# First attention layer: square roots and inverse sums by logarithm and exponential, values by transfers, two score groups issued ahead of the last transposes

## What was changed

The square root becomes a logarithm of the scaled product followed by an exponential of half of it, over the whole packed buffer in one instruction; the product is kept above zero by a maximum in the multiply, and the distances by a maximum on GpSimd. The sums are inverted on ScalarE, as the exponential of the negative logarithm, and no longer on VectorE. All these functions are in one table set, loaded once. The values are put into `Vm` by transfers that SyncE issues, and no longer by ScalarE. TensorE issues score groups 0 and 1 of turn b+2 ahead of the last third of transposes in step b; before, they stood at the beginning of step b+1. At the start the memsets of `causal`, `Qd`, `Vm` move from VectorE to GpSimd, and one wait of VectorE for the distance tables goes.

```diff
@@ first block
             def _(pool):
-                nc.gpsimd.memset(S2[:, 0:P * HALF], -NEG)
-                nc.gpsimd.memset(S2[:, P * HALF:], 0.0)
+                g = nc.gpsimd
+                g.memset(Vm[:], 0.0).then_inc(w_gpsimd, 1)
+                g.memset(S2[:, 0:P * HALF], -NEG)
+                g.memset(S2[:, P * HALF:], 0.0)
+                g.memset(causal[:], 0.0)
+                g.memset(Qd[:], 0.0)
+                pool.wait_ge(w_gpsimd, 1)
+                for u in range(2):
+                    for kb in range(2):
...
+                        g.memset(ones, 1.0)
             def _(dve):
...
-                v.memset(causal[:], 0.0)
-                v.memset(Qd[:], 0.0)
-                st.link(v.memset(Vm[:], 0.0))
-                for u in range(2):
-                    for kb in range(2):
...
-                        last = v.memset(ones, 1.0)
-                st.step(last)
                 dve.wait_ge(loaded, 16)
@@ second block, GpSimd, behind its pipeline
+                    pool.wait_ge(tables_landed, 16)
+                    g.tensor_scalar(tables[:, 0], tables[:, 0], 1e-10, None, ALU.max)
@@ first attention, SyncE
+                    def values(b, u):
+                        sp.wait_ge(pv_ready.sem, pv_ready.done(b, before=2))
+                        for kb in range(2):
+                            at = kb * H * P
+                            mine = Vm[:, u, at:at + H * (P + DK)].rearrange("p (h s) -> p h s", h=H)[:, :, 0:DK]
+                            sp.dma_start(mine, V[:, bass.ds(b * TT + kb, 1), :]
+                                         .rearrange("p t (h d) -> p (t h) d", h=H)).then_inc(v_landed[u], 16)
+                    for u in range(2):
+                        queries(u, u)
+                    with sp.Fori(1, B // 2) as i:
                         for u in range(2):
+                            queries(2 * i + u, u)
+                            values(2 * i + u - 2, u)
+                    for u in range(2):
+                        values(B - 2 + u, u)
@@ TensorE
                     def weighted_values(b, u):
-                        pe.wait_ge(v_ready.sem, v_ready.done(b))
+                        pe.wait_ge(v_landed[u], 16 * (b - u) + 32)
...
                     def step(b, u, there):
-                        if there(1):
-                            scores(b + 1, 1 - u, range(0, 2))
                         if there(-2):
                             weighted_values(b - 2, u)
...
                         if there(-2):
                             projection(b - 2, u)
+                        if there(2):
+                            scores(b + 2, u, range(0, 2))
                         if there(-1):
                             transposes(b - 1, 1 - u, (2,))
@@ ScalarE
-                            last = a.activation(at, at, ACT.Sqrt, scale=scale[:, u, k:k + 1])
-                        last.then_inc(root_ready.sem, 1)
+                            last = a.activation(at, at, ACT.Ln, scale=scale[:, u, k:k + 1])
+                        last.then_inc(log_ready.sem, 1)
 
                     def effects(b, u):
+                        act.wait_ge(log_ready.sem, log_ready.done(b))
+                        a.activation(Y[:, u], Y[:, u], ACT.Exp, scale=0.5).then_inc(root_ready.sem, 1)
                         act.wait_ge(root_ready.sem, root_ready.done(b))
                         for part in PARTS:
                             a.activation(Y[:, u, part], Y[:, u, part], ACT.Exp, scale=-1.0).then_inc(te_ready.sem, 1)
+
+                    def inverse_sums(b, u):
+                        act.wait_ge(pv_ready.sem, pv_ready.done(b))
+                        act.wait_ge(o_ready.sem, o_ready.done(b, before=2))
+                        a.activation(inv[:, u], psum[D:2 * D, 6 + u, 0:ROWS], ACT.Ln).then_inc(log_steps, 1)
+                        act.wait_ge(log_steps, b + 1)
+                        a.activation(inv[:, u], inv[:, u], ACT.Exp, scale=-1.0).then_inc(inv_ready.sem, 1)
...
-                    def values(b, u):
-                        act.wait_ge(pv_ready.sem, pv_ready.done(b, before=2))
-                        for kb in range(2):
...
-                            last = a.activation(mine, V[:, bass.ds(b * TT + kb, 1), :]
-                                                .rearrange("p t (h d) -> p (t h) d", h=H), ACT.Copy)
-                        last.then_inc(v_ready.sem, 1)
...
                             exponentials(b + 1, 1 - u)
+                        if there(-2):
+                            inverse_sums(b - 2, u)
                         if there(-1):
                             shifted_exponentials(b - 1, 1 - u)
                         if there(0):
                             effects(b, u)
                         if there(-1):
-                            values(b - 1, 1 - u)
                             probabilities(b - 1, 1 - u)
                     act.wait_ge(prepared, 3)
+                    a.preload_act_table_set("natural_log_exp_and_others")
@@ VectorE
-                    dve.wait_ge(tables_landed, 16)
...
-                        v.tensor_tensor(Y[:, u], Y[:, u], distance, ALU.mult).then_inc(y_ready1.sem, 1)
+                        v.scalar_tensor_tensor(Y[:, u], Y[:, u], 1e-20, distance, ALU.max, ALU.mult).then_inc(y_ready1.sem, 1)
...
                     def heads_outputs(b, u):
-                        st = Steps(dve, out_steps, 1, b)
-                        dve.wait_ge(pv_ready.sem, pv_ready.done(b))
+                        dve.wait_ge(inv_ready.sem, inv_ready.done(b))
                         dve.wait_ge(y_done.sem, y_done.done(b, before=2))
-                        st.link(v.reciprocal(inv[:, u], psum[D:2 * D, 6 + u, 0:ROWS]))
-
                         v.tensor_tensor(oT[0:D, u, 1:], psum[0:D, 6 + u, 1:ROWS], inv[:, u, 1:], ALU.mult).then_inc(o_ready.sem, 1)
-                        st.end()
```

More of the change, by code:

```diff
@@ L26 @@
 STEPS_TO_FILL = 2
-STEPS_TO_ABS = 19
+STEPS_TO_ABS = 17
 NEG = -1e30
@@ L239, in build @@
         tables_landed = sem("tables_landed")
-        w_vector, w_scalar, w_tensor = sem("w_vector"), sem("w_scalar"), sem("w_tensor")
+        w_vector, w_scalar, w_tensor, w_gpsimd = sem("w_vector"), sem("w_scalar"), sem("w_tensor"), sem("w_gpsimd")
         with nc.Block() as block:
@@ L247, in _ @@
             def _(pool):
-                nc.gpsimd.memset(S2[:, 0:P * HALF], -NEG)
-                nc.gpsimd.memset(S2[:, P * HALF:], 0.0)
+                g = nc.gpsimd
[8 more added lines that the diff above has]
+                        at = kb * H * P
+                        ones = Vm[:, u, at + D:at + D + H * (P + DK)].rearrange("p (h s) -> p h s", h=H)[:, :, 0:DK]
+                        g.memset(ones, 1.0)
             @block.vector
@@ L257, in _ @@
                 assert st.n == STEPS_TO_FILL
-                v.memset(causal[:], 0.0)
-                v.memset(Qd[:], 0.0)
-                st.link(v.memset(Vm[:], 0.0))
-                for u in range(2):
-                    for kb in range(2):
-                        at = kb * H * P
-                        ones = Vm[:, u, at + D:at + D + H * (P + DK)].rearrange("p (h s) -> p h s", h=H)[:, :, 0:DK]
-                        last = v.memset(ones, 1.0)
-                st.step(last)
                 dve.wait_ge(loaded, 16)
@@ L618, in build @@
             q_landed = [sem(f"q_landed{u}") for u in range(2)]
+            v_landed = [sem(f"v_landed{u}") for u in range(2)]
             NB = len(BANKS)
@@ L622, in build @@
             prepared = sem("prepared")
-            v_ready, y_ready1 = Signal("vm_ready"), Signal("dist_ready")
+            y_ready1 = Signal("dist_ready")
             s_ready, top_ready = Signal("s_ready", NB), Signal("top_ready", NB)
-            e_ready, root_ready, te_ready, y_used = Signal("e_ready"), Signal("root_ready"), Signal("te_ready", 2), Signal("effects_used")
+            e_ready, log_ready, root_ready, te_ready, y_used = Signal("e_ready"), Signal("log_ready"), Signal("root_ready"), Signal("te_ready", 2), Signal("effects_used")
             s2_ready, s2_short, t_ready, p_ready = Signal("s2_ready"), Signal("s2_short"), Signal("t_ready", 3), Signal("p_ready", 3)
-            pv_ready, o_ready, y_done, h_added = Signal("pv_ready"), Signal("o_ready"), Signal("proj_ready"), Signal("h_added")
-            scale_steps, shift_steps, out_steps = sem("attn_scale_steps"), sem("attn_shift_steps"), sem("attn_out_steps")
+            pv_ready, inv_ready, o_ready, y_done, h_added = Signal("pv_ready"), Signal("inv_ready"), Signal("o_ready"), Signal("proj_ready"), Signal("h_added")
+            scale_steps, shift_steps, log_steps = sem("attn_scale_steps"), sem("attn_shift_steps"), sem("attn_log_steps")
             AHEAD, BEHIND = 2, 2
@@ L633, in _ @@
                 def _(sp):
-                    open_signals(sp, [v_ready, y_ready1, s_ready, top_ready, e_ready, root_ready,
```

(26 more changed lines are left out.)

## The program it belongs to

```python
scores = einsum('bhqd,bhkd->bhqk', q, k) / sqrt(dk)
p_ = softmax(where(mask, scores, -1e32)) * mask
distcum, disttotal = cumsum(p_, -1), p_.sum(-1, keepdims=True)
dist = sqrt(clip((disttotal - distcum) * |i - j|, 0))
total_effect = clip(exp(dist * gamma), 1e-5, 1e5)
p = softmax(where(mask, scores * total_effect, -1e32))
out = einsum('bhqk,bhkd->bhqd', p, v) @ out_w.T + out_b
```

## Baseline

| what | value |
| --- | --- |
| profiled execution: time; span | 1101.46 us; 1099.5 us |
| VectorE busy over the span | 861.6 us (78%) |
| ScalarE busy over the span | 579.6 us (53%) |
| TensorE busy over the span | 833.6 us (76%) |
| 192 to 300 us (first attention): VectorE, ScalarE, TensorE busy of 108.0 | 98.41, 99.80, 82.98 us |
| 400 to 480 us (first attention): VectorE, ScalarE, TensorE busy of 80.0 | 75.84, 72.54, 63.83 us |
| 200 to 480 us, ScalarE: idle before the copies of transposed values, on TensorE | 15.0 us |
| 200 to 480 us, VectorE: idle before the masked scores, on TensorE | 9.1 us |
| start: TensorE's first matmul, released by the load of the weights | 4.81 us |
| start: VectorE's last instruction of the first block begins | 15.40 us |
| start: first memsets of S2 on GpSimd, 1024 and 2048 columns | 0.95 and 1.81 us |
| start: memsets of Qd (4096 columns) and Vm (4352 columns) on VectorE | 3.47 and 3.69 us |

### Profiler output for the unedited kernel

How to read it: one execution, slowest core, us unless ns; L and a number is a source line. 1 busy time by engine, 2 the same in 40 slices (tenths; PEclk the granted TensorE clock), 3 DMA queues, 4 the chain that set the end, 5 groups by cost and what they waited for, 6 DMA issues and landing times. The chain is left out here.

```text
span 1099.5 us, 19359 instructions
## 1 busy us (share of the span) xinstructions
PE 833.6 (76%) x5743; PEld 675.2 (61%) x5743; DVE 861.6 (78%) x2897; ACT 579.6 (53%) x1260; POOL 110.0 (10%) x86
## 2 busy tenths in 40 slices
PE   5877942778887787777539899988577777589897
PEld 2666632667776776667316777778355555366775
DVE  5777747899999999996457888887398888577774
ACT  1233336998999999987113333333143333255653
POOL 1111000000000000000001112111053334000000
PEclk9788876787887778777759999999698889588988
DMA  1003000000000000000000000000000000000000
GB/s 44 25 19 124 41 8 3 4 6 3 2 2 4 3 2 2 2 1 1 1 0 1 1 0 0 0 0 1 0 1 0 0 0 2 1 1 0 0 0 40
DMA packets 20331, 9.52 MB, mean 9 GB/s; under 512 B 17728, under 2 KB 19776, under 8 KB 19904
## 3 DMA queue, kind: packets, MB, share of 16 engines
q1 hardware_dynamic: 20288, 8.99, 3.1%
HBM read 6.89 MB, written 1.05 MB: 7 GB/s over the span
## 5 line engine op out<-in xcount | busy, mean ns | idle before, releaser
L656 PE MATMUL psum<-QK,Qd 128*128 (+12 forms) x512 | 100.4, 353 | 44.9 <-DVE top L805 35.1
L668 PE MATMUL psum<-W,S 128*128 128x128 f32 x384 | 83.1, 388 | 61.0 <-DVE S L842 31.4
L656 PEld LDWEIGHTS psum<-QK,Qd 128*128 128x128 f32 x512 | 92.5, 230 | 57.3 <-DVE top L805 41.5
L668 PEld LDWEIGHTS psum<-W,S 128*128 128x128 f32 x384 | 66.3, 201 | 70.5 <-issue 32.1
L218 PE MATMUL psum<-fill_x,fill_w 128*128 128x512 bf16 x225 | 87.8, 467 | 17.7 <-PEq L177 8.9
L683 PE MATMUL psum<-PT,Vm 128*128 128x128 f32 (+1 forms) x512 | 91.4, 339 | 3.5 <-issue 3.5
L1131 POOL TENSOR_TENSOR Wn<-Wn,winv 128x1024 f32<-128x1024 f32 x16 | 32.0, 2000 | 603.8 <-DVE winv L1169 603.8
L805 DVE CUSTOM_DVE_ANT_0 S<-psum,causal 128x256 f32<-128x256 f32 (+15 forms) x256 | 61.7, 296 | 33.1 <-PE psum L656 25.8
L683 PEld LDWEIGHTS psum<-PT,Vm 128*128 128x128 f32 x512 | 79.4, 199 | 10.9 <-issue 4.4
L731 ACT ACTIVATE Ex<-Ex,scale 128x256 f32<-128x256 f32 (+15 forms) x256 | 78.3, 395 | 10.9 <-DVE Ex L821 10.7
L814 DVE TENSOR_TENSOR_SCAN Ex<-tables_sb,Ex 128x2176 f32<-128x2176 f32 x16 | 74.8, 4675 | 6.9 <-ACT Ex L721 6.9
(11 more groups left out here) (303 smaller groups left out, 1922.5 us busy)
## 6 DMA issues: line engine op xcount, KB each, us to landing
tables_sb<-tables SPq DMA_DIRECT2D x1, 2176.0 KB, 8.2
chunks<-x_chunks SPq DMA_DIRECT2D x16, 128.5 KB, 2.1
Qd<-QK SPq DMA_DIRECT2D x128, 8.0 KB
W<-weights SPq DMA_DIRECT2D x1, 1842.0 KB, 12.2
out<-h_all SPq DMA_DIRECT2D x1, 1024.0 KB, 3.8
W<-weights SPq DMA_DIRECT2D x1, 655.5 KB, 4.0
```

The costliest lines, as they stand in the source:

```text
L656: last = t_.matmul(psum[:, (u * NB + n) % 2, at:at + SPAN[j]], Qd[:, u, j].rearrange("p h q -> p (h q)"), QK[:, bass.ds(b * ROWS, SPAN[j]) ...
L668: last = t_.transpose(psum[:, 2 + 2 * ((3 * u + c) % 2) + n // 4, (n % 4) * P:(n % 4 + 1) * P], S2[:, at:at + P], ident)
```

## Forecast, written ahead of the run

It took ScalarE to set the first attention's turn, with VectorE no longer limiting. Turns -3 us, start -3.6 us and filling -1.5 us summed to about -8 us: 1097 us, range 1087 to 1107 us.

## On the chip

Change in run time: +0.78%.

The changed kernel takes 1111.49 us (median of 18 runs) beside 1103.51 us (18 runs) of the kernel before: ratio 1.0078, 95% interval 1.006 to 1.0096. It is slower by about 8 us. The profiled execution took 1111.67 us with a span of 1109.9 us, beside 1099.5 us before, so 10.4 us of span are to be found between the two traces.

What follows compares the result with a forecast made beforehand.

Steps and rivals of the forecast that it cites:

- a turn's difference over 16 turns: First attention, ScalarE's turn: +3.1 us added against 2.95 dropped, less a 0.35 us wait: about -0.2 a turn, -3 us over 16.
- the start: First block: VectorE folds weights earlier, GpSimd has about 11 us of memsets; block ends near 12 us instead of 15.6, -3.6 us.
- the filling: Filling the first attention's pipeline: a table load or two fall away, partly given back by longer effects: -1.5 us.
- The warning of the other side: Root's extra pass delays ScalarE, score groups hold TensorE; turn grows 0.6 us to 22.6, kernel 1110 us; slower by over 0.3%: 0.15.
- The exponential over 2176 columns: ScalarE, each first-attention turn: added exponential estimated at 1.9 us, plus 0.2 us for the second exponential's wait on the first.
- the two instructions of the inverse: ScalarE, each first-attention turn: two added instructions of 256 columns, about 0.4 us each, 1.0 us with the wait between them.
- 2.95 us dropped: ScalarE, each first-attention turn: two table loads of 1.28 us and the 0.39 us copies go, 2.95 us together.
- its wait ahead of the exponentials: ScalarE, first attention: the 0.35 us a turn it waits for VectorE ahead of the exponentials goes.
- the last transposes' wait: ScalarE, first attention: its wait of about 1.2 us a turn stays, since they need the bank the first copy empties.
- VectorE relieved by 1.76 us a turn: First attention: VectorE loses the 1.76 us reciprocal and some score waits, falls to about 20 us a turn, no longer limits.

## Review

### Why the prediction was wrong

It forecast 1097 us, 8 us less than before; the kernel takes 1111.49 us beside 1103.51, ratio 1.0078 (1.006 to 1.0096).

**The main cause, which the prediction did not have.** The cost lies outside the steady turns that it added up. First, ScalarE is given the inverse of the sums of one turn (b-2) ahead of the shifted exponentials of the next (b-1). In whole turns that wait costs nothing, but in the last steps, where no exponentials of a next turn stand ahead of it, ScalarE stood still for 3.25 and 8.30 us. The stretch from the last scan to the last addition of the first attention took 55.3 us instead of 46.1. With only this order turned round in the last three steps the stretch took 47.2 us and the kernel 1103.9 us, ratio 0.9992 (0.9982 to 1.0002), 7 to 9.5 us less; with the reciprocal on VectorE again the stretch took 44.3 us and the kernel 1098.92 us. Second, GpSimd's pass that puts a floor under the distances ran for 5.70 us beside VectorE, whose two-column multiply took 5.30 us instead of 0.16. With the floor stored in the table instead the kernel took 1107.49 us, 4 to 6 us less; the pass added alone to the kernel before cost 5.5 us, 1108.97 beside 1103.26. With both put right it took 1097.8 us, ratio 0.9931 (0.9911 to 0.9951). That this agrees with the forecast of 1097 is partly luck, since terms in it were off both ways.

**The sum's step that failed** is its last: a turn's difference over 16 turns, plus the start, plus the filling, taken as the whole. The emptying of the pipeline had no term (measured: +9.3 us between the two traces), and the one instruction added to the second block was never priced (that block's stretch grew by 4.3 us). The warning of the other side, 1110 us, had nearly the right time, but not by its mechanism: it wanted a turn longer by 0.6 us, where 0.15 us was measured, and it had the score groups hold TensorE back, where they saved time.

**Steady turns: 0.2 us shorter forecast, 0.15 us longer measured.** The parts were well sized. The exponential over 2176 columns took 2.03 us up to the start of the next instruction (forecast 1.9 and 0.2 for the wait), and the two instructions of the inverse 0.74 us (forecast 1.0), against 2.95 us dropped. But the sum of ScalarE's work is not what sets the turn, and here this step of the forecast failed too. TensorE starts the weighted values when the last transposes are copied out, needs 5.5 us for them, then makes score group 2, and VectorE and ScalarE follow. What ScalarE saved turned into a wait: the forecast let its wait ahead of the exponentials, 0.35 us a turn, go, and from 200 to 480 us that wait went from 4.4 to 9.5 us. With the inverse on VectorE again, 9.6 us less work for ScalarE in that window, it went on to 19.1 us. That the last transposes' wait would stay was right in size: 12.5 us in that window beside 15.0.

**The score groups.** The prediction saw in their new place only a risk. With them at the beginning of the step again the kernel took 1134.84 us, and a turn 23.89 us instead of 22.2: they hold off 1.7 us a turn. The other edits alone thus lengthen the turn of 22.04 us by 1.85 us, though ScalarE's work is about the same. The place of the work counts. The added instructions stand between the exponentials and the copies of the transposed values: from the instruction behind the exponentials to the first copy it is 7.73 us instead of 5.11, and the dropped loads stood elsewhere. TensorE's wait for those copies ahead of its transposes was 29.5 us from 200 to 480 us with the scores put back, and 7.3 us in the kernel before. This reading is from the timelines; no run moved the added work alone.

**VectorE relieved by 1.76 us a turn: right, and worth nothing.** Its idle time before the masked scores, on TensorE, rose from 9.1 to 21.5 us in 280 us, where the forecast had it shrink, and it waited another 10.8 us for ScalarE's inverse. With the reciprocal back on VectorE a pair of turns took 44.06 us, 0.3 us less than with the inverse on ScalarE.

**The start: 3.6 us forecast, 1.7 us measured.** VectorE does start its folding at 4.80 us, but two of its instructions there are far longer than before, while GpSimd's memsets run. VectorE before:

```profile
11.06 0.20 DVE L271 TENSOR_SCALAR keep_high<-keep_high 128x64 f32<-128x64 f32 x1
...
12.09 0.56 DVE L279 TENSOR_SCALAR qkv_x<-W 128x64 f32<-128x64 f32 x3
```

and in the timeline of the changed kernel:

```profile
5.42 1.75 DVE L272 TENSOR_SCALAR keep_high<-keep_high 128x64 f32<-128x64 f32 x1
...
7.49 0.34 DVE L275 TENSOR_TENSOR conv_x<-W,keep_low 128x192 f32<-128x192 f32 x1
...
8.01 2.99 DVE L280 TENSOR_SCALAR qkv_x<-W 128x64 f32<-128x64 f32 x3
```

and GpSimd's memsets beside them:

```profile
5.28 1.85 POOL L251 MEMSET S<- 128x2048 f32 x1
...
7.37 3.51 POOL L253 MEMSET Qd<- 128x4096 f32 x1
```

L272 and L280 end within 0.12 us of the end of a memset. The two are 4.0 us longer than before. So the work left VectorE, and part of its time came back as a stall; that the memsets are its cause is read from these times, no run took them away.

**The filling: 1.5 us forecast, 3.8 us measured** (1.08 up to the first scan and 2.70 up to the fourth), the right sign and too small; no run took this gain apart.

### What to carry to other kernels

Price a software pipeline in three parts, filling, whole turns and emptying: an instruction that waits for nothing in a whole turn can be the longest wait of the last two, when what stood ahead of it is gone, and then everything behind it in its engine's order waits too. An added instruction outside the part that is being tuned needs a price of its own, and a wide GpSimd instruction can cost VectorE's time, 5.3 us here, beside its own. Where an engine sheds work and the turn does not get shorter, look for the wait that grew, and follow it through the other engines before moving more work.

### What the runs showed of the hardware

Some VectorE instructions were held up until a wide GpSimd instruction had nearly ended or ended, depending on the kinds of both. Beside GpSimd's TENSOR_SCALAR of 2176 columns VectorE's TENSOR_TENSOR of two SBUF inputs took 5.30 us instead of 0.16, and 5.31 us when the pass was added to the kernel before. Beside GpSimd's memset of Qd a TENSOR_TENSOR of VectorE took 0.34 us, as in the kernel before, while three TENSOR_SCALARs took 2.99 us instead of 0.56. The Trainium skill, page "SBUF — State Buffer", section "Who interferes with whom", says that a VectorE instruction with two SBUF inputs contends with a GpSimd instruction that reads SBUF and not with one that only writes it, and that tensor_scalar can take the pair of ports that both engines share, whereupon the one that issues second fully blocks. This trace agrees on all three, with the numbers above.

Logarithm and exponential needed no table load between them from 200 to 480 us, where the kernel before had 25 of 1.28 us. The Trainium skill, page "ScalarE: Activation LUTs", section "Table sets: the hidden batching unit", names the set that has both; the trace agrees. The logarithm took as long as the square root, 398 beside 395 ns in the mean. The transfers of the values (32 KB each) landed in 2.3 us, and TensorE's wait for them does not appear in the trace.
